# Attention masks added outside TensorE, keys and values spread from SBUF, half-pair feed-forward steps and new instruction orders in a four-stage conditioned kernel

### Which function is being tuned?

```python
# L0: adapter, one expert matrix for each sequence
hidden = gelu(x @ down_W.T + down_b)                    # 128 -> 32
hidden = hidden @ expert_W[idx].T + expert_b[idx] + domain_emb[idx]
x = layernorm(hidden @ up_W.T + up_b + x) * ln_gamma + ln_beta
# L1: attention with 16 heads of 8, scale and shift from a time step
emb = silu(sin_emb(timestep)) @ W_ada + b_ada
x = ln(x) * (1 + scale) + shift
scores = q @ k.T / sqrt(8) + attention_bias             # then -inf where src_mask
x = x + softmax(scores) @ v @ Wo + bo
x = x + gelu_sigmoid((ln(x) * g2 + beta2) @ W1 + b1) @ W2 + b2
# L2: feed-forward, weights chosen by sequence
x = layernorm(gelu(x @ Wi[e] + bi[e]) @ Wo[e] + bo[e] + x) * gamma[e] + beta[e]
# L3: causal attention and feed-forward, gated
x1 = x + attention(layernorm(x))
out = x + gate * (x1 + ff(layernorm(x1)) - x)
```

### What does the change do?

- `sc1` and `sc3` lose the mask products. For layer 1 the mask is added to the attention bias while that lies in SBUF, by a new step `fm` (GpSimd for seven tiles, VectorE for tile 2). For layer 3 a new step `sb3` on VectorE adds the causal mask while it takes the scores out of PSUM; `mx3` and `sub3` then work in SBUF.
- `q` and the key part of `kv` become `qk`, for a pair at a time; the value part becomes `v`. ScalarE copies keys (`ke`, with the bias) and mostly values (`ve`) to SBUF, and VectorE spreads them from there (`kx`, `vx`).
- A feed-forward pair is two half steps of two column blocks each, on one bank (`ff`, `act`, `fo`).
- Copies out of PSUM are given to either engine, step by step; `w_oh2` goes from VectorE to GpSimd; the time-step rows are kept in float32; ScalarE asks for its function tables ahead of its waits.
- The first DMAs are cut and ordered anew, waits that another wait implies are dropped (`KNOWN`, `waited`), and all five orders are new.

```diff
-WARM_UP = 36
+WARM_UP = 9
...
 PE_ORDER = """
-w_selb.0@0 w_sel.0@2 down.0@1 down.1@4 w_emb.0@5 expert.0@6 expert.1@7 w_bi.0@2 up.0@4 up.1@0 ada.0@4 ada.1@5
+w_sel.0@0 down.0@2 w_selb.0@3 expert.0@0 w_emb.0@3 up.0@4 ada.1@4 down.1@5 ada.0@6 expert.1@5 up.1@0 tr_b.0@6
...
 POOL_ORDER = """
-w_adb.0 w_oh3.0 xub.0 w_pre.0 w_rows.0 w_neg.0 xub.1 w_bis.0
+xub.0 xub.1 w_oh3f.0 xub.3 w_oh2.0 w_neg.0 xub.2 w_oh3.0 w_bqs.0 w_pre.0 fm.0 fm.1 w_rows.0 fm.7 fm.5 fm.3 fm.4
+w_bis.0 fm.6
...
-            sp.dma_start(x_in[:], a["x"].rearrange("t p d -> p t d")).then_inc(loaded["x"], 16)
+            sp.dma_start(x_in[:, 0:4], a["x"][0:4].rearrange("t p d -> p t d")).then_inc(loaded["x"], 16)
...
-                    for g in range(HG):
-                        pe.matmul(ps[:, at + g, 0:P].rearrange("p (h s) -> p h s", h=H4), ident_bf[:],
-                                  masked[:, None, :].broadcast_to([P, H4, S]), start=True, stop=False)
...
+                    tok = xt[:, ts[0]:ts[-1] + 1, :].rearrange("p t s -> p (t s)")
+                    for n in range(2):
+                        mm = pe.matmul(dst[:, n * 2 * P:(n + 1) * 2 * P], col("wqkv" + layer, n * D, D), tok,
+                                       start=True, stop=True)
...
-                    ins = dve.scalar_tensor_tensor(
-                        kex[:, i], bank("kv" + layer, i, P)[:, None, :].broadcast_to([P, H4, P]), bqk[:, n, 1:2],
-                        col("head_mask")[:, :, None].broadcast_to([P, H4, P]), ALU.add, ALU.mult)
+                    ins = dve.tensor_tensor(kex[:, i], kt[:, i, None, :].broadcast_to([P, H4, P]),
+                                            col("head_mask")[:, :, None].broadcast_to([P, H4, P]), ALU.mult)
...
+                elif name == "sb3":
+                    ready(dve, "sc3", t1)
+                    ins = dve.tensor_tensor(sc[:, i].rearrange("p (g h) s -> p g h s", g=HG), scores("sc3", i),
+                                            col("causal")[:, None, None, :].broadcast_to([P, HG, H4, S]), ALU.add)
...
+                elif name == "fm":
+                    ready(pool, "w_neg", 1)
+                    pool.wait_ge(fs_landed[i], 16)
+                    ins = pool.tensor_tensor(sc[:, i], sc[:, i], mask_neg[:, i, None, :].broadcast_to([P, H, S]), ALU.add)
```

More of the change, by code:

```diff
@@ L72 @@
 GRAIN = {
[L73 to L82, removed]
@@ L83 @@
-    2, "ct3": 2, "evct3": 2, "wo3": 2, "res4": 2, "base": 2, "stat_g": 2, "rstd_g": 2, "norm_g": 2, "tr_g":
-    2, "ev_g": 2, "ff3": 2, "act3": 2, "fo3": 2, "gate": 2, "store": 2,
+    "w_oh0": 1, "w_ang": 1, "w_oh2": 1, "w_bqs": 1, "w_oh3f": 1, "w_oh3": 1, "w_pre": 1, "xub": 2, "w_neg": 1,
+    "fm": 1, "w_rows": 1, "w_silu": 1, "w_sel": 1, "w_selb": 1, "w_selc": 1, "w_sbc": 1, "w_emb": 1, "w_embc": 1,
+    "w_bi": 1, "w_bic": 1, "w_bis": 1, "fs": 1, "down": 4, "gelu0": 4, "expert": 4, "ebias": 4, "up": 4, "res0": 2,
@@ L100 @@
+qk3.2@2 e1.6@0 v3.2@6 et.6@0 sc3.5@1 e1.7@6 sc3.4@0 et.7@6 e2.6@4 e2.7@6 tr_g.1@4 pt3.5@0 ff3.1@6 pt3.4@4
+ff3.2@0 ff3.0@1 ctx3.2@7 tr_f.3@4 ct3.2@7 qk3.3@4 ff3.3@1 wo3.2@7 sc3.7@2 v3.3@0 sc3.6@2 fo3.2@6 fo3.0@1 fo3.3@6
+pt3.7@2 pt3.6@3 tr_g.2@4 ctx3.3@3 ff3.5@4 ct3.3@3 ff3.4@6 wo3.3@3 fo3.4@6 fo3.5@6 tr_g.3@7 fo3.1@1 ff3.6@7
+ff3.7@6 fo3.6@7 fo3.7@7
 """
 DVE_ORDER = """
[L102 to L103 removed]
@@ L114 @@
-gate.3
+w_oh0.0 w_ang.0 w_selc.0 w_sbc.0 ebias.0 w_embc.0 res0.0 res0.1 stat_a.0 stat_a.1 aff_a.0 stat_b.0 aff_a.1
+stat_b.1 ebias.1 aff_b.0 aff_b.1 res0.3 res0.2 stat_a.3 stat_a.2 kx1.0 kx1.1 aff_a.2 sb1.1 stat_b.2 mx1.1 sb1.0
+mx1.0 sub1.1 sub1.0 vx1.0 vx1.1 aff_b.2 kx1.2 cn1.0 fm.2 aff_a.3 kx1.3 res1.0 stat_c.0 stat_b.3 norm_c.0 sb1.2
+aff_b.3 vx1.2 mx1.2 kx1.4 sb1.3 mx1.3 sub1.2 sub1.3 res2.0 vx1.3 kx1.5 sb1.4 kx1.7 vx1.5 mx1.4 cn1.1 kx1.6
+evct1.1 sub1.4 sb1.5 res1.1 stat_c.1 mx1.5 vx1.4 sub1.5 sb1.6 res3.1 res3.0 norm_c.1 stat_e.0 ev_c.1 sb1.7 cn1.2
@@ new lines @@
+wl.15 wl.16 wl.17 wl.18 wl.19 wl.20 wl.21 wl.22 wl.23 wl.24 wl.25 wl.26 wl.27 wl.28 wl.29 wl.30 wl.31 store.1
+store.0 store.2 store.3
+"""
+FILL = {}
+KNOWN = """
+expert.0:w_selc down.1:res0 ada.0:res0 expert.1:gelu0 up.1:gelu0 up.1:ebias up.1:w_embc up.1:w_selc tr_b.0:aff_b
+qk1.0:ev_b v1.0:res0 qk1.1:ev_b sc1.1:aff_b sc1.1:ebias sc1.1:qe1 sc1.1:ke1 sc1.1:res0 w_bi.0:res0 pt1.1:sb1
+pt1.0:sb1 ctx1.0:evpt1 tr_b.2:aff_b ct1.0:cn1 wo1.0:evct1 sc1.2:evpt1 sc1.2:ev_b sc1.2:ve1 sc1.2:w_bic v1.2:qe1
@@ L162 @@
     "tr_f": ("ev_f",),
-    "q3": ("qe3",),
-    "kv3": ("kex3", "vbd3"),
-    "sc3": ("mx3", "sub3"),
+    "qk3": ("qe3", "ke3"),
+    "v3": ("ve3",),
+    "sc3": ("sb3",),
     "pt3": ("evpt3",),
@@ L191, in banks_of @@
         first[name, unit] = bank
+        if name in TWO_PARTS and unit % 2:
+            before[name, unit] = []
+            continue
         used = range(bank, bank + BANKS.get(name, 1))
@@ L304, in build, with ready @@
         stored = sem("stored")
-        def ready(eng, name, tiles):
-            eng.wait_ge(done[name], units_until(name, tiles))
+        waited = {}
+        def ready(eng, name, tiles, first=None):
+            for engine, count in value_of(name, tiles, tiles - 1 if first is None else first).items():
+                signal = kind_of(name), engine
+                if waited.get((eng, signal), 0) < count:
+                    waited[eng, signal] = count
+                    eng.wait_ge(done[signal], count)
         def weights(eng, t):
@@ L396, in _ @@
                 dst = bank(name, i)
+                if name == "fill":
+                    for _ in range(FILL[i]):
+                        pe.matmul(dst, idle_bf[:, 0:P], idle_bf[:], start=True, stop=True)
+                    continue
                 ts = tiles_of(name, i)
```

469 lines of the change are left out of this document (281 added, 188 removed), and 5 rows, old and new, of the table GRAIN.

### Where does the old version spend its time?

One profiled execution on the slowest core, in us unless ns is written; L12 is line 12 of the kernel. 1 busy time (PEld: TensorE's weight loads), 2 busy tenths in 40 slices (PEclk: granted clock), 3 DMA queues, 4 the chain that ended last, 5 costly groups with the idle time before them and its releaser, 6 DMA issues.

```text
span 176.3 us, 6271 instructions
## 1 busy us (share of the span) xinstructions
PE 138.0 (78%) x2582; PEld 101.3 (57%) x2582; DVE 118.7 (67%) x340; ACT 93.9 (53%) x188; POOL 15.5 (9%) x22
## 2 busy tenths in 40 slices
PE   7919800198786499999987889999999869776893
PEld 7405500085465378558575668776479648664592
DVE  3625469978998979074965697638846998645611
ACT  0630330412555239499679696794696338832640
POOL 0007996000000000000000000000000000000000
PEclk9999999999999879999999999999999999996699
DMA  3789997667577600001677567777000100010001
GB/s 73 203 222 283 390 376 233 197 204 210 212 213 204 201 4 0 4 2 18 237 224 219 170 206 209 194 224 227 7 2 4 35 4 4 0 33 0 0 0 59
DMA packets 10970, 23.39 MB, mean 133 GB/s; under 512 B 2302, under 2 KB 5286, under 8 KB 10943
## 3 DMA queue, kind: packets, MB, share of 16 engines
q1 hardware_dynamic: 9746, 22.81, 42.5%
...
HBM read 22.48 MB, written 0.52 MB: 130 GB/s over the span
## 4 chain that ended last, share of the span: by engine, by line
PE 51%; DVE 21%; issue 7%; ACT 7%; SPq 5%; DMA 4%; POOL 3%; DVEq 0%; POOLq 0%
PE ps L534 9%; PE ps L542 8%; PE ps L561 5%; DMA kex<-in_rows 4%; PE ps L550 4%; PE ps L390 3%; PE ps L485 3%; DVE nrm L687 3%; DVE bn L770 3%; DVE res L691 3%; PE ps L480 2%; PE ps L508 2%; PE ps L470 2%; PE ps L529 2%; PE ps L475 2%
## 5 line engine op out<-in xcount | busy, mean ns | idle before, releaser
L534 PE MATMUL ps<-xt,tab 128*128 128x256 f32 x64 | 18.4, 439 | 1.6 <-DVE xt L787 1.3
L620 ACT ACTIVATE lnv<-mv,eps 128x2 f32<-128x2 f32 x24 | 7.0, 293 | 22.6 <-DVE mv L773 22.3
L542 PE MATMUL ps<-tab,pt 128*128 128x128 f32 x128 | 16.8, 281 | 0.0
L534 PEld LDWEIGHTS ps<-xt,tab 128*128 128x128 f32 x64 | 13.7, 225 | 4.2 <-issue 2.2
L542 PEld LDWEIGHTS ps<-tab,pt 128*128 128x128 f32 x128 | 15.6, 192 | 0.2
L803 DVE SCALAR_TENSOR_TENSOR kex<-ps,bqk,tab 128x512 f32<-128x512 f32 x16 | 11.9, 745 | 3.3 <-PE ps L485 3.3
L649 ACT ACTIVATE pt<-ps,tab 128x256 f32<-128x256 f32 x32 | 12.5, 477 | 1.5 <-PE ps L534 1.3
L593 ACT ACT_TABLE_LOAD x9 | 11.5, 1283 | 2.7 <-DVE mv L773 2.0
L470 PE MATMUL ps<-tab,res 128*128 128x128 f32 x16 | 3.7, 320 | 11.7 <-DVE res L691 11.7
L639 ACT ACTIVATE pt<-ps 128x512 f32<-128x512 f32 x16 | 9.4, 594 | 4.2 <-PE ps L508 4.1
L631 ACT ACTIVATE qt<-ps,bqs 128x128 f32<-128x128 f32 x16 | 5.8, 364 | 10.1 <-PE ps L475 10.1
...
## 6 DMA issues: line engine op xcount, KB each, us to landing
...
```

The costliest lines, as they stand in the source:

```text
L534: mm = pe.matmul(ps[:, BANK_OF[name, i] + c // 2, (c % 2) * 2 * P:(c % 2 + 1) * 2 * P], col("w1" + layer, c * P, P), tok, start=True, stop ...
L542: mm = pe.matmul(y, hg[:, i, c, n * P:(n + 1) * P], col("w2" + layer, c * D, D), start=False, stop=(c == C - 1))
```

### What were the times without the change?

| | us |
|---|---|
| three runs | 177.86, 180.58, 183.02 |
| median | 180.58 |
| the profiled execution, from first to last instruction (its span) | 176.3 |

### What was expected?

No engine bounded the whole; TensorE bounded stage B at 93%, and in the head it waited 11.7 us for VectorE. Stages 22.8 + 47 + 58 + 36.3 = 164.1 against 176.3, so 180.58 - 12.2 = 168.4 us, range 157 to 179.

### Did it help?

Run time went down by 9.4%.

The changed kernel takes **162.77 us** (median of four runs, 161.06 to 164.97) against 180.12 us for the kernel before on the same chip: a ratio of **0.906**, with a 95% interval of 0.897 to 0.916. The forecast was 168.4 us, range 157 to 179. The profiled execution took 163.04 us with a span of 161.2.

What follows compares the result with a forecast made beforehand.

Steps and rivals of the forecast that it cites:

- the head: Stretch up to the first `tr_b`: forecast at 22.8 us, 11.4 less, because reordering ends TensorE's 11.7 us wait for VectorE.
- the walk without a hold: Head's new order added up with old durations, no VectorE instruction held by GpSimd: first `tr_b` at 20.8 us.
- The hold: VectorE's two-SBUF-input instructions wait for a GpSimd instruction's end: 0.99 us each, 2 us in the head, 4 in stage A.
- The sign named for them: On VectorE, `kx`, `vx` and `sub` would show maxima of 1 to 2 us only while `fm` runs.
- the holds eat the gain: Rival, chance 0.09: all 29 two-tensor VectorE instructions in head and stage A wait for GpSimd, 28.7 us; time 191 us.
- Stage A: First `tr_b` to first `e2`: forecast at 47 us, 0.5 more than before, with VectorE's work at 34.5 us.
- TensorE's sum: TensorE's busy time over the whole kernel: would fall from 138.0 to 125.4 us by fewer mask, query and key products.
- Stage B: First to last `e2`: forecast at 58 us, 5.7 more, from VectorE's 52.8 us of work at 91%.
- Two engines want nearly the same 52 us: In stage B: VectorE needs 52.8 us and TensorE 52, so a 91% share was taken instead of one engine's 93%.
- The tail: After the last `e2`: forecast at 36.3 us, 6.9 less, with TensorE's 28.2 us of work at the earlier 78%.
- the step from span to time: Whole kernel: the profiled span was taken to lie 4.3 us under the median of the runs.
- The prices of sources: VectorE's spreads: reading from SBUF (681 ns) gains nothing over one input in PSUM (683 ns).

Runs made afterwards that it cites:

- e8: The changed kernel with the bias rows of both L2 products (`e1`, `e2`) left out, sixteen products less on TensorE: 161.47 us.
- e10: The changed kernel with the 32 causal mask products of layer 3 put back on TensorE and nothing taken away: 165.42 us.
- e11: The changed kernel without layer 3's softmax maximum and the L2 bias rows, and with copies for the gelus behind the head: 157.94 us.
- e2: The changed kernel with four waits that keep GpSimd's instructions out of the stretches where VectorE has its layernorms, same work: 154.56 us.
- e7: The kernel before the change with only the order of the head changed: 174.63 us.
- e5: The changed kernel with the maximum and its subtraction left out of the layer-3 softmax: 164.91 us.
- e6: The kernel before the change with all 64 mask products left out and no masks added anywhere: 180.33 us.

### Why the prediction came out as it did

*The direction was right, and the head for the reason given, with luck in the number.* The first `tr_b` was forecast at 22.8 us and came at 23.76, within the 21 to 25 us named; the wait of the earlier trace rows fell from 11.7 to 0.4. But the walk without a hold gave 20.8 us, and e8, e10 and e11, which have 0.2 to 0.6 us of holds there, start at 19.5 to 20.1. In the profiled execution of the change the holds in the head were 4.3 us (the 5.02 us shown, less twice 0.35) where I had taken 2. The walk was a little too long, the holds too short.

*The hold was mis-sized, because its model was.* I let an instruction wait for the end of the GpSimd instruction that it meets, at most 0.99 us each, 6 us in all. The trace shows 11.5: a held instruction stays out as long as GpSimd's instructions follow one another, 3.97 us through five. In the earlier trace rows, from which I took the model, GpSimd's instructions stand 0.06 and 0.08 us apart, and each hold ended with one of them; in the row that held the change there is no gap. VectorE's sum without them was right, 118.0 us (129.5 less 11.5) against 120. The sign named for them missed: `vx` and `sub` were never held (maxima 693 and 692 ns), and one `kx` took 2.95 us, not 1 to 2. The rival "the holds eat the gain" named the mechanism (it would have needed 18.2 us). e2 prices it: taking 8 of the 11.5 us away makes the kernel 6 us faster by the ratios (0.906 less 0.872, of 179) and 7.5 us by the spans.

*Stage A* came out at 45.7 us against 47, by errors that offset each other: VectorE's own work was 32.7 us (39.9 less the holds) where I had 34.5, the holds 7.2 where I took 4, and VectorE stood idle for 5.8 us where I had left 8.6. The table suggests what bounds this part: the first `e2` comes 12 to 15 us later than the sum of VectorE's work up to there in every kernel with the new order, and 23 us later before the change. VectorE is as busy up to there as before (57.0 and 57.4 us), because holds of 11.5 us, where there were 4.0, took back what its own work had lost; what went is 11 us of its idling. Which of the new orders took it away is shown in part only: the head's order alone brings the first `e2` 4.3 us forward (e7). The pair-wise queries and keys, the half steps, the copies on either engine and the new DMAs were not tried alone.

*TensorE's sum* was forecast at 125.4 us and measured at 136.7. The float32 time-step rows were priced at nothing and cost 5.4 us; the pair-wise products took 11.4 us (line 561) where I had 9.2. The rest is spread over many rows. The time-step products lie ahead of the first `e2`, and what they cost there no run shows.

*Stage B* was forecast at 58 and measured at 59.4, with the wrong engine in the sum. I divided VectorE's 52.8 us by 0.91; VectorE had 51.2, and e5 shows that this is not what counts. TensorE's term, 52 us, measured 54.3, and it filled 91% of the stage, the share that I had put beside VectorE: that the numbers agree is luck. The step "Two engines want nearly the same 52 us" fails: taking 5.8 us off the second one moved nothing.

*The tail* is the largest miss of the four, 32.3 us against 36.3. TensorE's work there was 26.9 us where I had 28.2, and it filled 83% of the time where I kept the 78% of before.

*The sum*: 161.2 against 164.1, 2.9 us, with errors of both signs in its terms. The rest of the miss is the step from span to time. I set 4.3 us over the profiled span by taking the median of the runs; in the runs after it is 1.8 us each time, and the runs of before, with both numbers known, have 2.3 to 3.0. The median had been taken for an offset that was partly the spread of the runs.

*The prices of sources* held: undisturbed, the spreads and `sub` from SBUF take 683 ns, `sb1` and `sb3` with an input in PSUM 684 and 688 ns. The Trainium skill, page "VectorE: DVE Perf Modes", section on the TRN2 errata, gives the SBUF source the smaller fixed cost; the rows after show no such saving either.

*That taking the masks off TensorE is worth something* was in the sum as 6.5 us of TensorE. On the kernel before it is worth nothing (e6); in the new order putting half of them back costs about 2 us (e10). By the spans, the gain of this change is mainly the idling before the first `e2` (11 us of the 15.1 us) and a denser stage B and tail (95.6 to 91.7 us).
